# Lane 1's routing weights: sigmoid as silu(v)/v, its steps spread over the expert steps and two more engines, and a later transpose

### What does this kernel compute?

```python
logits = jnp.dot(x.astype(jnp.float32), Wr) + br             # (T, 32)
aff = jax.nn.sigmoid(logits)
top_v, top_i = jax.lax.top_k(aff, K)                         # K = 8
top_w = top_v / (jnp.sum(top_v, axis=-1, keepdims=True) + 1e-09)
w_full = jnp.zeros((T, e_total), hidden_states.dtype)
w_full = w_full.at[jnp.arange(T)[:, None], top_i].set(top_w)
gate = silu(jnp.einsum('th,ehi->eti', x, Wg) + bg[:, None, :])
up = jnp.einsum('th,ehi->eti', x, Wu) + bu[:, None, :]
down = jnp.einsum('eti,eih->eth', gate * up, Wd) + bd[:, None, :]
routed = jnp.einsum('te,eth->th', w_full, down)
```

### What was edited?

Lane 1's route is put in other places. Its logits are computed after step 10 instead of 11. GpSimd makes a copy of them that is nowhere zero, ScalarE takes Silu of it (the function of the expert steps) instead of Exp, and VectorE the reciprocal. GpSimd multiplies the mask of the selected experts by the reciprocal and by the silu, later adds 1e-9, takes the power -1 and scales; ScalarE makes the high part, GpSimd the low part. VectorE keeps the top 8, the marks, one reciprocal and the sum, put between `hidden` and `weigh` of steps 11 to 14. TensorE transposes the weights between `gate_up(17)` and `weights(17)` and the two dummy matmuls are gone. Lane 0's route is the same operations in the same order.

```diff
...
+TINY = 1e-18
...
@@ -356,6 +360,38 @@
                 pool.wait_ge(ln_eps[l], k + 1)
                 pool.tensor_tensor(rstd[l][:, :], veps[l][:, :], neg_half[:, :], ALU.pow).then_inc(ln_rstd[l], 1)
+            def route_safe():
+
+                pool.wait_ge(r_lg[1], 1)
+                pool.tensor_tensor(safe[:, :, :], lg[1][:, :, :], lg[1][:, :, :], ALU.mult).then_inc(r_safe, 1)
+                pool.wait_ge(r_safe, 1)
+                pool.tensor_scalar(safe[:, :, :], safe[:, :, :], TINY * TINY, TINY, ALU.is_lt, ALU.mult).then_inc(r_safe, 1)
+                pool.wait_ge(r_safe, 2)
+                pool.tensor_tensor(safe[:, :, :], safe[:, :, :], lg[1][:, :, :], ALU.add).then_inc(r_safe, 1)
+
+            def selected():
+
+                pool.wait_ge(r_step[1], 2)
+                pool.tensor_tensor(wfull[1][:, :, :], wfull[1][:, :, :], zap[1][:, :, :], ALU.mult).then_inc(r_safe, 1)
+                pool.wait_ge(r_sig[1], 1)
+                pool.wait_ge(r_safe, 4)
+                pool.tensor_tensor(wsel[1][:, :, :], sig[1][:, :, :], wfull[1][:, :, :], ALU.mult).then_inc(r_step[1], 1)
+
+            def route_weights():
+
+                pool.wait_ge(r_step[1], 4)
+                pool.tensor_scalar(wsum[1][:, :], wsum[1][:, :], 1e-9, None, ALU.add).then_inc(r_step[1], 1)
+                pool.wait_ge(r_step[1], 5)
+                pool.tensor_tensor(wsum[1][:, :], wsum[1][:, :], minus_one[:, :], ALU.pow).then_inc(r_step[1], 1)
+                pool.wait_ge(r_step[1], 6)
+                pool.tensor_tensor(wfull[1][:, :, :], wsel[1][:, :, :],
+                                   wsum[1][:, :].unsqueeze(2).to_broadcast([P, NB, E]), ALU.mult).then_inc(r_step[1], 1)
+                parts = WS[1][:, :, :].rearrange("p b (r c e) -> p b r c e", r=2, c=2)
+                hi, lo = parts[:, :, :, 0, :], parts[:, :, :, 1, :]
+                twice = wfull[1][:, :, :].unsqueeze(2).to_broadcast([P, NB, 2, E])
+                pool.wait_ge(r_step[1], 8)
+                pool.tensor_tensor(lo, twice, hi.bitcast(F32), ALU.subtract).then_inc(r_w[1], 1)
+
             def residual_bias(l, k):
                 if k == 0:
                     pool.wait_ge(ld_x[l], 16)
@@ -373,6 +409,7 @@
             def constants():
                 pool.memset(neg_half[:, :], -0.5).then_inc(set_half, 1)
+                pool.memset(minus_one[:, :], -1.0).then_inc(set_half, 1)
                 for l in range(LANES):
                     pool.memset(V1[l][:, :, :, AHD:AHD + 1], 1.0).then_inc(set_v1, 1)
@@ -444,6 +481,9 @@
             norm_scale(1, 1)
             norm_scale(0, 2)
             norm_scale(1, 2)
+            route_safe()
+            selected()
+            route_weights()
         @block.scalar
         def _(act):
@@ -532,10 +572,21 @@
                 for b in range(NB):
                     exp_scores(q, b)
-            def route_exp(l):
-
-                act.wait_ge(r_lg[l], 1)
-                act.activation(sig[l][:, :, :], lg[l][:, :, :], ACT.Exp, scale=-1.0).then_inc(r_sig[l], 1)
+            def weights_hi():
+
+                act.wait_ge(r_step[1], 7)
+                hi = WS[1][:, :, :].rearrange("p b (r c e) -> p b r c e", r=2, c=2)[:, :, :, 0, :]
+                act.activation(hi, wfull[1][:, :, :].unsqueeze(2).to_broadcast([P, NB, 2, E]), ACT.Copy).then_inc(r_step[1], 1)
+
+            def route_exp():
+
+                act.wait_ge(r_lg[0], 1)
+                act.activation(sig[0][:, :, :], lg[0][:, :, :], ACT.Exp, scale=-1.0).then_inc(r_sig[0], 1)
+
+            def route_silu():
+
+                act.wait_ge(r_safe, 3)
+                act.activation(sig[1][:, :, :], safe[:, :, :], ACT.Silu).then_inc(r_sig[1], 1)
             def weights_out(l):
                 act.wait_ge(r_wp[l], 1)
@@ -672,7 +723,7 @@
             norm_hi(0, 2)
             exp_scores(6, 0)
             exp_scores(6, 1)
-            route_exp(0)
+            route_exp()
             exp_scores(7, 0)
             exp_scores(7, 1)
             silu_gate(0)
@@ -686,11 +737,13 @@
             norm_hi(1, 2)
             silu_gate(10)
             silu_gate(11)
-            route_exp(1)
-            silu_gate(12)
-            silu_gate(13)
+            route_silu()
+            for n in range(12, 16):
+                silu_gate(n)
+            weights_hi()
+            silu_gate(16)
             weights_out(1)
-            for n in range(14, 20):
+            for n in range(17, 20):
                 silu_gate(n)
             sum_out(0)
             for n in range(20, 33):
@@ -817,44 +870,63 @@
                 dve.wait_ge(b_mtp, q + 1)
                 dve.tensor_tensor(QS[l][:, gi, :], QS[l][:, gi, :].bitcast(F32), lane_t[l], ALU.add).then_inc(b_mq, 1)
-            def route_top(l):
+            def route_logits(l):
                 dve.wait_ge(r_lp[l], 1)
                 dve.tensor_tensor(lg[l][:, :, :], lane_tiles(l, E),
                                   of(rt, RT, "br").unsqueeze(1).to_broadcast([P, NB, E]), ALU.add).then_inc(r_lg[l], 1)
+
+            def route_top(l):
+
                 dve.wait_ge(r_lg[l], 1)
                 for t in range(NB):
                     dve.max(top8[l][:, t, :], lg[l][:, t, :]).then_inc(r_top[l], 1)
+
+            def route_marks(l):
+
                 for t in range(NB):
                     dve.wait_ge(r_top[l], t + 1)
                     dve.match_replace(zap[l][:, t, :], top8[l][:, t, :], lg[l][:, t, :], -3.0e38).then_inc(r_zap[l], 1)
                 dve.wait_ge(r_zap[l], NB)
                 dve.tensor_tensor(wfull[l][:, :, :], lg[l][:, :, :], zap[l][:, :, :], ALU.not_equal).then_inc(r_step[l], 1)
-            def route_weights(l):
-
-                steps = [1]
-
-                def done(ins):
-
-                    steps[0] += 1
-                    ins.then_inc(r_step[l], 1)
-                    dve.wait_ge(r_step[l], steps[0])
-
-                dve.wait_ge(r_sig[l], 1)
-                done(dve.tensor_scalar(sig[l][:, :, :], sig[l][:, :, :], 1.0, None, ALU.add))
-                done(dve.reciprocal(sig[l][:, :, :], sig[l][:, :, :]))
-                done(dve.tensor_tensor(wsel[l][:, :, :], wfull[l][:, :, :], sig[l][:, :, :], ALU.mult))
-                done(dve.tensor_reduce(wsum[l][:, :], wsel[l][:, :, :], AX.X, ALU.add))
-                done(dve.tensor_scalar(wsum[l][:, :], wsum[l][:, :], 1e-9, None, ALU.add))
-                done(dve.reciprocal(wsum[l][:, :], wsum[l][:, :]))
-                done(dve.tensor_tensor(wfull[l][:, :, :], wsel[l][:, :, :],
-                                       wsum[l][:, :].unsqueeze(2).to_broadcast([P, NB, E]), ALU.mult))
-                parts = WS[l][:, :, :].rearrange("p b (r c e) -> p b r c e", r=2, c=2)
+            def affinity():
+
+                dve.wait_ge(r_sig[0], 1)
+                dve.tensor_scalar(sig[0][:, :, :], sig[0][:, :, :], 1.0, None, ALU.add).then_inc(r_step[0], 1)
+                dve.wait_ge(r_step[0], 2)
+                dve.reciprocal(sig[0][:, :, :], sig[0][:, :, :]).then_inc(r_step[0], 1)
+
+            def safe_reciprocal():
+
+                dve.wait_ge(r_safe, 3)
+                dve.wait_ge(r_step[1], 1)
+                dve.reciprocal(zap[1][:, :, :], safe[:, :, :]).then_inc(r_step[1], 1)
+
+            def selected_sum(l):
+
+                if l == 0:
+                    dve.wait_ge(r_step[0], 3)
+                    dve.tensor_tensor(wsel[0][:, :, :], wfull[0][:, :, :], sig[0][:, :, :], ALU.mult).then_inc(r_step[0], 1)
+                dve.wait_ge(r_step[l], 4 - l)
+                dve.tensor_reduce(wsum[l][:, :], wsel[l][:, :, :], AX.X, ALU.add).then_inc(r_step[l], 1)
+
+            def route_weights():
+
+                dve.wait_ge(r_step[0], 5)
+                dve.tensor_scalar(wsum[0][:, :], wsum[0][:, :], 1e-9, None, ALU.add).then_inc(r_step[0], 1)
+                dve.wait_ge(r_step[0], 6)
+                dve.reciprocal(wsum[0][:, :], wsum[0][:, :]).then_inc(r_step[0], 1)
+                dve.wait_ge(r_step[0], 7)
+                dve.tensor_tensor(wfull[0][:, :, :], wsel[0][:, :, :],
+                                  wsum[0][:, :].unsqueeze(2).to_broadcast([P, NB, E]), ALU.mult).then_inc(r_step[0], 1)
+                dve.wait_ge(r_step[0], 8)
+                parts = WS[0][:, :, :].rearrange("p b (r c e) -> p b r c e", r=2, c=2)
                 hi, lo = parts[:, :, :, 0, :], parts[:, :, :, 1, :]
-                twice = wfull[l][:, :, :].unsqueeze(2).to_broadcast([P, NB, 2, E])
-                done(dve.tensor_copy(hi, twice))
-                dve.tensor_tensor(lo, twice, hi.bitcast(F32), ALU.subtract).then_inc(r_w[l], 1)
+                twice = wfull[0][:, :, :].unsqueeze(2).to_broadcast([P, NB, 2, E])
+                dve.tensor_copy(hi, twice).then_inc(r_step[0], 1)
+                dve.wait_ge(r_step[0], 9)
+                dve.tensor_tensor(lo, twice, hi.bitcast(F32), ALU.subtract).then_inc(r_w[0], 1)
             def hidden(n):
                 u = STEPS[n][1]
@@ -1001,8 +1073,12 @@
```

(30 more changed lines are left out.)

### What does the profiler show before the change?

The page is one execution under the profiler, slowest core; times in us unless marked ns, Lnnn a source line. Parts: engine busy times, 40 slices in busy tenths (PEclk is TensorE's granted clock), DMA queues, the critical chain, the costliest instruction groups (busy, mean ns, idle before and its releaser), DMA issues.

```text
span 126.2 us, 3339 instructions; the slowest of 8 cores (123.0 to 126.2 us)
## 1 busy us (share of the span) xinstructions
PE 114.0 (90%) x1308; PEld 93.5 (74%) x1308; DVE 89.7 (71%) x244; ACT 72.4 (57%) x141; POOL 28.4 (22%) x50
## 2 busy tenths in 40 slices
PE   7997965899899997979998989999996999999991
PEld 2336854767775864869696878999976999999991
DVE  0576662894669579887989696788898767677751
ACT  4035949987998863456488586434592343434340
POOL 8351637993049221300002000002000000000000
PEclk9999999779999999999999999999999999999999
DMA  1929994000000008100000000000000000100001
GB/s 39 246 59 259 286 328 161 0 5 0 10 0 5 0 5 306 47 5 0 0 5 0 0 5 0 3 0 0 5 0 0 0 0 3 47 0 0 0 0 42
DMA packets 2558, 5.91 MB, mean 47 GB/s; under 512 B 240, under 2 KB 1776, under 8 KB 2160
## 3 DMA queue, kind: packets, MB, share of 16 engines
q1 hardware_dynamic: 2256, 5.25, 13.5%
q10 hardware_dynamic: 288, 0.46, 1.3%
HBM read 5.45 MB, written 0.26 MB: 45 GB/s over the span
## 4 chain that ended last, share of the span: by engine, by line
PE 57%; DVE 14%; DMA 14%; ACT 8%; issue 4%; SPq 1%; ACTq 0%; DVEq 0%
DMA raw_gate<-gate_in 9%; PE bank L1317 9%; PE bank L1036 8%; PE bank L1038 7%; PE bank L1037 7%; DMA proj<-proj_in 4%; PE bank L1042 3%; PE bank L1235 3%; PE bank L1300 3%; PE bank L1054 2%; PE bank L1253 2%; PE bank L1215 2%; DVE negm L799 2%; ACT HMK L498 2%; ACT KB L504 1%
## 5 line engine op out<-in xcount | busy, mean ns | idle before, releaser
L548 ACT ACTIVATE phi<-bank,rt 128x256 f32<-128x256 f32 x34 | 16.0, 474 | 22.6 <-PE bank L1038 22.6
L1317 PE MATMUL bank<-expf,raw_gate 128*128 128x256 f32 x60 | 17.8, 378 | 0.0
L1036 PE MATMUL bank<-XTH,GATE 128*128 128x256 f32 x34 | 14.6, 429 | 0.1
L867 DVE SCALAR_TENSOR_TENSOR upm<-bank,rt,phi 128x256 f32<-128x256 f32 x22 | 10.6, 483 | 5.4 <-ACT phi L548 5.2
L1036 PE MATMUL bank<-XTH,CH 128*128 128x256 f32 x32 | 10.4, 325 | 3.5 <-DVE CL L742 1.8
L1054 PE MATMUL bank<-zeros 128*128 128x512 bf16 x33 | 12.0, 502 | 0.9 <-POOL zeros L372 0.9
L751 DVE SCALAR_TENSOR_TENSOR phi<-expf,bank 128x512 f32<-128x512 f32 x11 | 7.4, 683 | 6.6 <-ACT expf L469 4.6
L799 DVE TENSOR_REDUCE negm<-bank 128x4 f32<-128x512 f32 x16 | 10.3, 683 | 1.0 <-PE bank L1215 0.9
L528 ACT ACTIVATE PT<-bank 128x512 f32<-128x512 f32 x16 | 8.7, 599 | 4.0 <-PE bank L1235 3.9
L879 DVE TENSOR_TENSOR expf<-upm,bank 128x256 f32<-128x256 f32 x22 | 9.3, 422 | 2.4 <-PE bank L1300 0.5
L504 ACT ACTIVATE KB<-KS,xat 128x512 fp32r<-128x512 f32 x16 | 10.8, 718 | 0.0
(11 more groups left out here) (162 smaller groups left out, 299.9 us busy)
## 6 DMA issues: line engine op xcount, KB each, us to landing
raw_gate<-gate_in SPq DMA_DIRECT2D x1, 1088.0 KB, 11.8
raw_up<-up_in SPq DMA_DIRECT2D x1, 1088.0 KB, 14.0
raw_gate<-down_in SPq DMA_DIRECT2D x1, 1088.0 KB, 4.8
xat<-xat_in SPq DMA_DIRECT2D x1, 775.5 KB, 6.6
X<-x_in SPq DMA_DIRECT2D x2, 128.0 KB, 4.5
proj<-proj_in ACTq DMA_DIRECT2D x1, 256.0 KB, 5.2
ctxT<-ctx_in SPq DMA_DIRECT2D x1, 256.0 KB, 7.5
wqkv<-wqkv_in ACTq DMA_DIRECT2D x1, 192.0 KB, 3.7
```

What stands on the lines that cost most here:

```text
L548: act.activation(silu[n % 3], gu_bank[n % 2][:, 0:LW], ACT.Silu, bias=of(rt, RT, "gate_b")[:, u:u + 1]).then_inc(f_s, 1)
L867: dve.scalar_tensor_tensor(out=dst, in0=gu_bank[n % 2][:, LW:2 * LW], scalar=of(rt, RT, "up_b")[:, u:u + 1], in1=silu[n % 3], op0=ALU.add, ...
L1036: pe.matmul(dst, wh, mh, start=start, stop=False)
L1317: pe.matmul(dst, raw_down[:, u, :], hid[n % 4], start=first, stop=last).then_inc(f_d, 1)
```

### How fast was the old version?

| | |
|---|---|
| Time, median of 3 runs | 127.83 us |
| Profiled execution: its time | 128.34 us |
| Its span, slowest core (0) | 126.2 us, granted clock 0.986 |
| Spans of the other cores | 123.0 to 125.2 us |
| Busy: PE / DVE / ACT / POOL | 90 / 71 / 57 / 22% |
| Chain that ended last: PE / DVE / ACT | 57 / 14 / 8% |
| First matmul of gate_up(11) starts | 89.32 us |
| First matmul of the logits, after step 11 | 90.58 us |
| First matmul of gate_up(12) starts | 91.36 us |
| DVE's routing of lane 1, lg to WS | 91.91 to 95.51 us |
| POOL tensor_tensor of 128x256, of 128x384 | 0.73 us, 1.0 us |
| ACT table loads around its exponential | 90.98 and 92.55 us, 1.28 us each |
| Granted clock in the stretches from 64 to 124 us | 1.00 |

### What happened to the run time?

Change in run time: -0.61%.

The changed kernel takes 126.66 us against 127.37 us for the kernel before (medians of 22 runs each), a ratio of 0.9939 with a 95% interval of 0.9912 to 0.9965: a gain of 0.78 us by the ratio. The medians are over all runs; the ratio leaves out the slow ones, in which cores ran at a lower clock.

The account below looks back on a forecast made before the run. TensorE was taken as the limit in the expert steps, with room on VectorE and ScalarE. The terms, 2.28 - 0.9 - 0.3 - 0.2 = 0.9 us gained, gave 126.9 us, range 125.9 to 128.0.

Parts of the forecast that it names:

- The stall in step 13: Steps 13 and 14 start 3.54 us apart against 1.26: lane 1's routing costs TensorE 2.28 us, which the change removes.
- ScalarE's two table loads: Around lane 1's exponential in the old order: they go too, but end before the old chain does; no gain counted.
- The two dummy matmuls ahead of the transposes: Before lane 1's transposes, in TensorE's wait for VectorE's last routing operation: they lie inside it; no gain counted.
- What the transposes cost at their new place in step 17: Behind gate_up(17): transposes 0.49 us, then weights(17) waits for the 0.38 us copy; 0.9 us in all, with starts between.
- The logits one step earlier: Lane 1's logits find XTL written only at 89.59, where TensorE could take them at 89.32: 0.3 us of waiting.
- VectorE's extra work between two products: Marks and reciprocal between hidden(12) and hidden(13) take more than a step's slack: 0.2 us lost.
- The new chain of routing operations: Lane 1's weights, through GpSimd, VectorE and ScalarE: estimated ready near 97.8, against transposes near 98.7.
- the strongest way to the other side: Chain ends 2.3 us later than estimated, silu(16) held behind the high part, TensorE waits at step 17: about 128.3 us.

### Why was the prediction right?

**The main cause of the gain is that lane 1's routing no longer stands on VectorE as one piece ahead of a product that TensorE waits for.** Before, step 13 took 3.54 us, where a step takes 1.26. In the changed kernel it takes 1.27, and the 11 steps from 9 to 19 take 16.10 us instead of 16.93 (0.80 to 0.84 us less, core by core). The whole kernel gained 0.78 us (ratio 0.9939, 0.9912 to 0.9965). Two other parts of the change are needed for it. With an exponential in place of the silu the gain was lost, and with only the transposes moved there was none. No kernel has VectorE's row spread with the transposes left in step 13. There they would probably wait longer than before: in the changed kernel (core 6) the weights are ready at 98.36 us, and step 14 starts at 93.88. Nor does a run tell how much of the spreading could have been had on VectorE alone, without GpSimd.

The forecast time, 126.9 us, started from 127.83 us, the median of three runs; over 22 runs the kernel before takes 127.37, so the gain, not the time, is what to compare.

**The stall in step 13, forecast at 2.28 us: TensorE waits for VectorE's last routing operation before it transposes the weights.** It is gone as forecast. The step behind it took 1.15 us, 0.11 less than usual, and that went too, so it was worth 2.17 us. That wait is the one that the profile names, but there was a second behind it. With only the transposes moved to step 17 and the dummy matmuls taken out, step 13 still took 3.54 us, because TensorE's gate and up products of step 14 need VectorE's product of step 12, hidden(12), which VectorE started only behind its routing. That kernel took 1.0187 of the kernel before (1.0091 to 1.0283), in part for a fall of the clock told of below. The forecast sum holds because the change removes both waits. The prediction did not name the second, and by its reasoning the later transposes alone would have removed the stall.

**ScalarE's two table loads, forecast to be worth nothing.** True for the old order: with them removed there (a silu for the exponential) the stretch stayed 16.93 us and the ratio was 1.0026 (0.9987 to 1.0066). In the new order they would take all of the gain and more: with an exponential in place of the silu, the changed kernel's stretch was 18.2 us and its time 1.0146 of the kernel before. The silu of step 12, which the loads had delayed unseen behind VectorE's row, is needed at once when that row is spread. The prediction spoke only of the old order. The Trainium skill ("ScalarE: Activation LUTs", "What ACT_TABLE_LOAD costs") gives about 1283 ns for a load; the traces have 1.28 us each time.

**The two dummy matmuls ahead of the transposes, forecast to lie inside the wait.** Without them the kernel before kept its stretch of 16.93 us and its time (1.0017, 0.9968 to 1.0066).

**What the transposes cost at their new place in step 17, forecast at 0.9 us.** It took 0.96 (2.22 - 1.26). Of that 0.42 us is waiting for ScalarE's copy of the transposed weights: with two matmuls, the `down` products of step 14, put into that wait the stretch fell to 15.68 us. That kernel took 0.9857 of the kernel before (0.9788 to 0.9926).

**The logits one step earlier, forecast at 0.3 us of waiting for XTL, the low part of the activations.** Steps 10 to 12 took 2.21 + 1.16 + 1.27 = 4.64 us instead of 1.15 + 2.04 + 1.16 = 4.35: 0.29 us. No run moved the logits alone, so this part is read from the two traces. XTL ended at 89.38 and the logits started at 89.52, 0.40 us behind the 89.12 at which TensorE would have gone on; the forecast had counted only to the end of XTL. Their six matmuls took 0.66 us to the next start instead of 0.78, which made up for it.

**VectorE's extra work between two products (the marks of the selected experts and a reciprocal), forecast at 0.2 us.** This term was mis-sized. Step 14 took 1.45 us, 0.19 over, and shortening the reciprocal from 0.55 to 0.16 us brought it to 1.27. But the steps behind, 1.21 and 1.20 us instead of 1.26, made up most of it, and with the short reciprocal the stretch gained only 0.05 us. So the term is worth 0.09 us. What the prediction missed is that a late product shifts a step and need not shift all that follow.

Summed, with 0.01 us more in step 13: 2.17 - 0.96 - 0.29 - (0.01 + 0.19 - 0.05 - 0.06) = 0.83 us, as measured; forecast was 0.9. The two largest errors, 0.11 us too much for the stall and 0.11 us too much for VectorE's work, cancel each other. That the sum came so close is in part luck.

**The new chain of routing operations, forecast to be ready 0.9 us ahead of the transposes (97.8 against 98.7).** It was ready, but with only 0.28 us to spare: 98.36 against 98.64 on core 6, where step 9 starts 0.20 us earlier than on the core that the forecast was made from, so 98.56 and 98.84 by its clock. The chain was 0.8 us later than estimated, and the strongest way to the other side, a late chain that stalls step 17, was nearer than the prediction had it. GpSimd's copy of the logits was not what made it late: it was complete at 91.98, though its compare with a multiply took 0.46 us against the 0.3 estimated, and VectorE's reciprocal of it started only at 94.33, behind the marks, which ran from 93.42 to 94.09. From that reciprocal to the last subtraction, which took 0.46 us, the chain needed 4.03 us, with 0.03 to 0.14 us between the end of an operation and the start of the next. The prediction gave only the chain's end, so which of its parts was mis-sized stays open.

### What carries over to other kernels?

A wait on the profile names what came last; before moving the waiting instruction, ask what the next one would wait for, since here the transposes and the following expert step waited for the same row of VectorE operations, and moving the transposes alone made the kernel slower. A cost that is hidden by a stall (here 2.9 us from the end of one silu to the start of the next, for two table loads and an exponential) has to be removed together with the stall. When a small product must go through another engine and back, put independent work of the waiting engine in between: two matmuls moved ahead by one line of the program shortened the 11 steps by 0.42 us.

### What did the runs show of the hardware?

With the transposes moved away and VectorE's row left as it was, TensorE did nothing for 1.93 us (on core 0 its last two matmuls there started at 90.45 and took 0.59 us, and the next started at 92.97). On cores 0, 2, 5 and 6 the granted clock then fell to the lower of its two levels, 1.2 GHz; on cores 1, 3, 4 and 7, with the same gap, it stayed at 2.4. Core 0 and then core 1 by stretch (busy time of each engine, PEclk, DMA share, GB/s):

```profile
core 0: us, PE busy (x) PEld busy (x) DVE busy (x) ACT busy (x) POOL busy (x), PEclk, DMA share, GB/s
...
92.00:94.00 2.00, 1.03 (x8) 1.06 (x9) 1.78 (x6) 0.00 (x0) 0.00 (x0) 1.00 0.00 0
94.00:96.00 2.00, 2.00 (x11) 1.95 (x10) 1.15 (x3) 0.66 (x2) 0.00 (x0) 0.60 0.05 8
96.00:98.00 2.00, 2.00 (x10) 1.82 (x10) 0.90 (x2) 0.29 (x1) 0.00 (x0) 0.55 0.00 0
98.00:100.00 2.00, 1.52 (x13) 1.23 (x11) 0.91 (x2) 0.95 (x3) 0.00 (x0) 1.00 0.00 0
```

```profile
92.00:94.00 2.00, 0.57 (x5) 0.60 (x6) 1.81 (x7) 0.06 (x1) 0.00 (x0) 1.00 0.00 0
94.00:96.00 2.00, 2.00 (x17) 1.92 (x15) 1.52 (x4) 0.72 (x2) 0.00 (x0) 1.00 0.04 8
96.00:98.00 2.00, 2.00 (x16) 1.92 (x16) 1.39 (x3) 0.70 (x2) 0.00 (x0) 1.00 0.00 0
```

The rows from 94 to 98 have 0.60 and 0.55 on core 0, a mix of the two levels (0.50 from 94.5 to 97), with TensorE busy all the time; then 1.00 again. Matmuls of 128x256 start 0.21 us apart there instead of 0.12. It cost 1.55 us (19.45 against 17.90), more than the moved transposes themselves. The fall comes after TensorE had resumed: about 1.4 us after on cores 0 and 5, and 0.5 to 0.7 us after on cores 2 and 6, worked out from the clock in short stretches. The Trainium skill ("TensorE: Matmul & The Clock Gate", "HAM oscillation — how this bites in real kernels") tells of kernels whose matmuls run cold again after each wait; the trace agrees that the clock can fall after a wait, and shows that cores which run the same program need not share it. In the kernel with the exponential in the new order one core of eight did the same (core 3, clock 0.68 and 0.50 from 94 to 98 us, a stretch of 19.78 us instead of 18.2). There TensorE did nothing for 1.51 us. In the kernel before no core did, neither with its dummy matmuls (1.01 us) nor without them (1.45 us), so in these executions the dummy matmuls were not needed for the clock. Whether the length of the gap decides it, no run here shows. The profiled changed kernel shows no fall in this stretch on any core; its gap at step 17 is 0.47 us.
